# The key/value preparation of the second cross attention, moved into the second RMS norm and the routing

### What does this kernel compute?

```python
x = x + tanh(g_xattn[0]) * L0_xattn(layernorm(x), ctx_1024)     # cross attention 0
x = x + tanh(g_ffn[0])   * L0_ffn(layernorm(x))                 # RMS norm, self attention, RMS norm, top-4 of 16 experts
x = x + tanh(g_xattn[1]) * L1_xattn(layernorm(x), ctx_1024)     # cross attention 1, the one that the change takes apart
x = x + tanh(g_ffn[1])   * L1_ffn(layernorm(x))

def L1_xattn(x, y):                          # x (2, 512, 512), y = context (2, 1024, 256); 16 heads of 32
    y_main, y_dca = y[:, :-16], y[:, -16:]   # the last 16 tokens have weights of their own
    k, v = y_main @ Wk + bk, y_main @ Wv + bv
    k_dca, v_dca = split(y_dca @ Wkv_dca + bkv_dca)
    q = ln_head(x @ Wq + bq, qn_w, qn_b)     # layer norm over each head's 32 columns
    k, k_dca = ln_head(k, kn_w, kn_b), ln_head(k_dca, kn_dca_w, kn_dca_b)
    return (attn(q, k, v) + attn(q, k_dca, v_dca)) @ Wo + bo
```

### What was edited?

The front stage's key/value part becomes a function of its own, `key_values`, whose steps are called from the programs of the second RMS norm and of the routing: two prologue pieces in the first three tiles, five steps in the other tiles, one each at three places of the routing, the last 14 behind it. Its loads are issued ahead of the norm's tiles. Its stores are waited for by SyncE, ScalarE, VectorE and GpSimd before the experts begin. Low parts of the keys (`stlo`) move from VectorE to GpSimd, low parts of the context to VectorE; the stores are of one unit each instead of two. The front stage that is left makes the queries; its weights and the first turns' keys and values are loaded when the experts' matmuls are done (s_freed), and its queries as soon as each batch's four tiles are stored. The centring of the query weight stands in VectorE's program ahead of the layer norm's statistics. SBUF tensors are placed anew.

```diff
@@ -627,9 +629,7 @@
                 sp.wait_ge(s_y, y_count(0))
                 sp.dma_start(wrow[:, :], a[weight].partition_broadcast(P)).then_inc(s_rnw, 16)
                 if rows:
-                    for t in range(NT):
-                        sp.wait_ge(s_rnh, k * NT + t + 1)
-                        sp.dma_start(rows[0][t * P:(t + 1) * P, :], hslot[:, (t % 2) * D:(t % 2 + 1) * D]).then_inc(rows[1][t % 2], 16)
+                    kv["loads"](sp)
...
                     act.activation(hi[:, :, t * P:(t + 1) * P], banks[t % 2][:, :].rearrange("p (c n) -> p c n", c=KC),
                                    ACT.Copy).then_inc(s_rnhi, 1)
+                    if rows:
+                        act.dma_start(rows[0][t * P:(t + 1) * P, :], hslot[:, (t % 2) * D:(t % 2 + 1) * D]).then_inc(rows[1][t % 2], 16)
+                        if t < RMS_FIRST:
+                            kv["ACT0"](act, 2 * t)
+                            kv["ACT0"](act, 2 * t + 1)
+                        else:
+                            kv["ACT"](act, t - RMS_FIRST)
...
                     if t >= 1:
                         low(t - 1)
+                        if rows and t in (1, RMS_FIRST):
+                            kv["DVE0"](dve, t // RMS_FIRST)
+                        if rows and t > RMS_FIRST:
+                            kv["DVE"](dve, t - 1 - RMS_FIRST)
                 low(NT - 1)
+                if rows:
+                    kv["DVE"](dve, NT - 1 - RMS_FIRST)
...
+                    if rows and t >= RMS_FIRST:
+                        kv["PE"](pe, t - RMS_FIRST)
...
+            def loads(sp):
+                sp.wait_ge(s_const, CONST0)
+                sp.wait_ge(s_stash, STASH0)
+                sp.dma_start(wkvraw[:, :, :, :].rearrange("p c h d -> p c (h d)"),
+                             a["wkv"].rearrange("(c p) n -> p c n", p=P)).then_inc(s_wi, 16)
+                sp.dma_start(wdraw[:, :, :, :].rearrange("p c k d -> p c (k d)"),
+                             a["L1_xattn_Wkv_dca"].rearrange("(c p) n -> p c n", p=P)).then_inc(s_wi, 16)
+                for b in range(B):
+                    sp.dma_start(ctxraw[b][:, :, :], ctx_stash.rearrange("p (c t) -> p c t", c=VC)[:, :, b * S2:(b + 1) * S2]).then_inc(s_stash, 16)
+                sp.dma_start(bd[:, :, :].rearrange("p k d -> p (k d)"), a["L1_xattn_bkv_dca"].partition_broadcast(P)).then_inc(s_const, 16)
+                sp.dma_start(bkv[:, :, :].rearrange("p h d -> p (h d)"), a["bkv"].partition_broadcast(P)).then_inc(s_const, 16)
+                for k, name in enumerate(("qn_w", "qn_b", "kn_w", "kn_b", "kn_dca_w", "kn_dca_b")):
+                    for r in range(HPG):
+                        sp.dma_start(nw[r * HD:(r + 1) * HD, k:k + 1], a[f"L1_xattn_{name}"].unsqueeze(1)).then_inc(s_const, 16)
+                sp.dma_start(part[:, :], a["c_part"]).then_inc(s_const, 16)
...
+            def vector_prologue(dve, n):
+                state, step, centre = centring(dve)
+                state["base"] = stage["centring"]["done"]
+                if n:
+                    dve.wait_ge(s_const, CONST0 + KV_CONSTS)
+                    centre(bkv[:, :, 0:HD], wmean[:, 2 * VC * NH:(2 * VC + 1) * NH], None)
+                    centre(head_columns(bd[:, 0, :]), wmean[:, (2 * VC + 1) * NH:], None)
+                    dve.tensor_scalar(nw[:, 0:2], nw[:, 0:2], SCALE, None, ALU.mult).then_inc(s_cw, 1)
+                    stage["centring"]["done"] += state["done"]
+                    return
+                dve.wait_ge(s_wi, WI0 + 32)
...
+            def vector(dve, s):
+                state, step, _ = centring(dve)
+                state["base"] = stage["centring"]["done"]
+
+                def add(u, kind, out):
+                    o = index[(u, kind)]
+                    dve.wait_ge(s_pj, PJ0 + o + 1)
+                    return dve.tensor_tensor(out, head_columns(PJ[o % 4][:, :]), bias(u, kind), ALU.add)
+
+                u = s
+                if u < len(units):
+                    if u >= 4:
+                        dve.wait_ge(s_ft, u - 3)
+                    add(u, "k", kt[u % 4][:, :, :]).then_inc(s_add, 1)
...
+                u = s - 1
+                if 0 <= u < len(units):
+                    dve.wait_ge(s_sq, u + 1)
+                    dve.tensor_reduce(var[:, u * NH:(u + 1) * NH], sq[u % 2][:, :, :], AX.X, ALU.add).then_inc(s_var, 1)
+                    dve.wait_ge(s_dev, u + 1)
+                    dve.reciprocal(rdev[:, u * NH:(u + 1) * NH], dev[:, u * NH:(u + 1) * NH]).then_inc(s_rd, 1)
...
+            def gpsimd(pool):
+                for n, kind in enumerate(("k", "v", "dk", "dv")):
+                    raw, parts = weight(kind)
+                    pool.wait_ge(s_wh, WH0 + B + n + 1)
+                    pool.tensor_tensor(parts[1], raw, parts[0].bitcast(F32), ALU.subtract).then_inc(s_wl, 1)
+                for s in range(STEPS):
+                    u = s - 1
+                    if 0 <= u < len(units):
+                        pool.wait_ge(s_rd, u + 1)
+                        x = kt[u % 4][:, :, :]
+                        pool.tensor_tensor(x, x, rdev[:, u * NH:(u + 1) * NH].unsqueeze(2).to_broadcast(list(x.shape)),
+                                           ALU.mult).then_inc(s_nrm, 1)
+                    u = s
+                    if u < len(units) and units[u][0] == "k":
+                        n = u - B
+                        hi, lo = values_parts(n % 2)
+                        pool.wait_ge(s_vh, n + 1)
+                        pool.tensor_tensor(lo, pairs_of(vt[n % 2]), hi.bitcast(F32), ALU.subtract).then_inc(s_vl, 1)
+                    u = s - TLAG - 1
+                    if B <= u < len(units):
+                        n = u - B
+                        i = n % 2
+                        pool.wait_ge(s_fh, u + 1)
+                        if n >= 2:
+                            pool.wait_ge(s_st[i], 16 * 2 * (n // 2))
+                        pool.tensor_tensor(stlo[i][:, :, :], tt[u % 2][:, :, :], sthi[i][:, :, :].bitcast(F32), ALU.subtract).then_inc(s_fl, 1)
...
+            def tensor(pe, s):
+                u = s
+                if u < len(units):
+                    if u == 0:
+                        pe.wait_ge(s_wl, 4)
+                        pe.wait_ge(s_xlo, B)
...
+        RMS_FIRST = 3
+        kv_place = {"rms": range(0, NT - RMS_FIRST), "turned": range(5, 6), "picked": range(6, 7), "gated": range(7, 8), "after": range(8, 22)}
+
+        def kv_steps(name, engine, where):
+            for s in kv_place[where]:
+                kv[name](engine, s)
...
+                kv["stores"](sp)
+                stored(sp)
+
+            def stored(engine):
+                for i in range(2):
+                    engine.wait_ge(s_st[i], 16 * NC_T)
+                    engine.wait_ge(s_vst[i], 16 * NC_T // 2)
+
+            def gpsimd(pool):
+                kv["POOL"](pool)
+                stored(pool)
...
+                kv_steps("ACT", act, "turned")
                 act.wait_ge(s_ch, NT + 3)
                 act.activation(logit[:, :, :], logit[:, :, :], ACT.Exp).then_inc(s_ex, 1)
+                for place in ("picked", "gated", "after"):
+                    kv_steps("ACT", act, place)
+                stored(act)
...
+                kv_steps("PE", pe, "turned")
...
+                kv_steps("PE", pe, "picked")
...
+                for place in ("gated", "after"):
+                    kv_steps("PE", pe, place)
+                pe.wait_ge(s_fh, kv["units"])
...
+                kv_steps("DVE", dve, "turned")
...
+                kv_steps("DVE", dve, "picked")
...
+                kv_steps("DVE", dve, "gated")
...
+                kv_steps("DVE", dve, "after")
+                stored(dve)
...
+                dve.memset(scrap[:, 51:52], 0.0).then_inc(s_freed, 1)
...
+                pe.transpose(banks[6][:, 0:P], ident[:, :], ident[:, :]).then_inc(s_freed, 1)
...
+                sp.wait_ge(s_freed, 2)
+                sp.dma_start(wqraw[:, :, :], a["L1_xattn_Wq"].rearrange("(c p) n -> p c n", p=P)).then_inc(s_wi, 16)
+                for i in range(2):
+                    sp.wait_ge(s_st[i], 16 * NC_T)
+                    sp.wait_ge(s_vst[i], 16 * NC_T // 2)
+                for b in range(B):
+                    load_keys(sp, 0, b)
+                    load_values(sp, 0, b)
+                load_out(sp, 0)
+                for t in range(NT):
+                    i = t % SLOTS
+                    sp.wait_ge(s_fl, KVL + t + 1)
+                    sp.dma_start(zq[0, :, :, t * P:(t + 1) * P].rearrange("j p t -> p j t"), sthi[i][:, :, :].bitcast(F32)).then_inc(s_qst[i], 16)
+                    sp.dma_start(zq[1, :, :, t * P:(t + 1) * P].rearrange("j p t -> p j t"), stlo[i][:, :, :].bitcast(F32)).then_inc(s_qst[i], 16)
+                    if t % QT == QT - 1:
+                        for i in range(SLOTS):
+                            sp.wait_ge(s_qst[i], QST0[i] + 32 * (t // QT + 1))
```

(188 more changed lines are left out.)

510 lines of the change are left out of this document (207 added, 303 removed).

### What does the profiler show before the change?

One profiled execution on the slowest core, in us unless ns is written; L12 is line 12 of the kernel. 1 busy time (PEld: TensorE's weight loads), 2 busy tenths in 40 slices (PEclk: granted clock), 3 DMA queues, 4 the chain that ended last, 5 costly groups with the idle time before them and its releaser, 6 DMA issues.

```text
span 2986.4 us, 46041 instructions
## 1 busy us (share of the span) xinstructions
PE 2409.3 (81%) x14781; PEld 2001.7 (67%) x14789; DVE 1789.4 (60%) x3820; ACT 1472.2 (49%) x3029; POOL 1093.7 (37%) x1483
## 2 busy tenths in 40 slices
PE   6999999999958988889974899898057488889355
PEld 3878787878747888888863888887045376767232
DVE  3555555555544666666644554554467587878576
ACT  3444444444435666666642333332035586777543
POOL 0232323232304444444422656554454354444000
PEclk9999999999978999999985999999579799999787
DMA  3000000000000000000003455453626642331100
GB/s 107 19 18 11 7 18 18 11 7 18 0 29 11 19 18 18 18 18 18 18 11 108 154 174 176 156 175 113 185 77 219 169 99 68 80 86 64 74 8 21
DMA packets 111034, 195.02 MB, mean 65 GB/s; under 512 B 18336, under 2 KB 54432, under 8 KB 109024
## 3 DMA queue, kind: packets, MB, share of 16 engines
q1 hardware_dynamic: 97392, 159.59, 17.3%
q0 software_dynamic: 6640, 21.76, 2.2%
q10 hardware_dynamic: 6912, 12.59, 1.1%
HBM read 149.87 MB, written 44.04 MB: 65 GB/s over the span
## 4 chain that ended last, share of the span: by engine, by line
PE 66%; DVE 13%; issue 8%; ACT 7%; POOL 2%; DMA 2%; SPq 1%; DVEq 0%; ACTq 0%; POOLq 0%
PE pair L1768 8%; PE pair L535 6%; PE pair L1784 5%; PE pair L1066 5%; PE pair L1116 4%; PE pair L563 4%; PE pair L2453 4%; PE pair L496 4%; PE pair L521 3%; PE pair L1138 3%; PE pair L2436 3%; PE pair L2465 2%; PE pair L1100 2%; PE pair L552 2%; PE pair L502 2%
## 5 line engine op out<-in xcount | busy, mean ns | idle before, releaser
L433 ACT ACTIVATE x_p<-x_p,x_least 128x1024 f32<-128x1024 f32 x128 | 147.2, 1150 | 307.7 <-DVE x_least L389 307.7
L1440 POOL TENSOR_TENSOR e_w<-e_raw,e_w 128x2048 fp32r<-128x2048 f32 x48 | 220.4, 4593 | 153.7 <-ACT e_w L1406 153.6
L373 DVE TENSOR_TENSOR x_pT<-pair,x_pT 128x512 fp32r<-128x512 f32 x256 | 164.3, 684 | 121.2 <-ACT x_pT L452 121.2
L1768 PE MATMUL pair<-m_h,e_w 128*128 128x320 f32 x1536 | 229.5, 310 | 2.7 <-POOL e_w L1440 2.7
L1768 PEld LDWEIGHTS pair<-m_h,e_w 128*128 128x128 f32 x1536 | 228.0, 189 | 4.5 <-issue 3.1
L467 POOL TENSOR_TENSOR x_carry<-x_rtotal 128x1 f32<-128x1 f32 x128 | 24.9, 195 | 558.3 <-DVE x_rtotal L366 558.3
L535 PE MATMUL pair<-x_pT,x_v 128*128 128x256 f32 x1536 | 208.3, 292 | 9.2 <-DVE x_pT L373 9.2
L2365 DVE TENSOR_REDUCE z_most<-pair 128x1 f32<-128x1008 f32 x128 | 153.9, 1203 | 95.7 <-PE pair L2475 78.9
L535 PEld LDWEIGHTS pair<-x_pT,x_v 128*128 128x128 f32 x1536 | 192.7, 193 | 26.4 <-issue 18.4
L563 PE MATMUL pair<-x_kT,x_qT 128*128 128x512 f32 x768 | 207.3, 405 | 0.0
L978 ACT ACTIVATE s_p<-s_p,s_least 128x128 f32<-128x128 f32 (+3 forms) x256 | 143.6, 561 | 123.4 <-DVE s_least L888 123.4
(11 more groups left out here) (322 smaller groups left out, 6112.6 us busy)
## 6 DMA issues: line engine op xcount, KB each, us to landing
e_raw<-in_L_ffn_w SPq DMA_DIRECT2D x48, 1024.0 KB
y_rows<-hslot ACTq DMA_DIRECT2D x48, 256.0 KB, 4.6
z_v<-z_vst SPq DMA_DIRECT2D x16, 768.0 KB, 3.6
z_kS<-z_k SPq DMA_DIRECT2D x24, 512.0 KB, 10.4
z_vS<-z_v SPq DMA_DIRECT2D x8, 1536.0 KB, 6.7
f_raw<-in_L_ffn_w SPq DMA_DIRECT2D x2, 4096.0 KB, 13.5
z_qS<-z_q SPq DMA_DIRECT2D x24, 256.0 KB, 4.5
s_wraw<-in_L_ffn_wq SPq DMA_DIRECT2D x9, 512.0 KB, 4.3
```

What stands on the lines that cost most here:

```text
L373: dve.tensor_tensor(pT[1][:, keys, q * P:(q + 1) * P], TR[j][:, :].rearrange("p (k n) -> p k n", n=P), pT[0][:, keys, q * P:(q + 1) * P].b ...
L1440: pool.tensor_tensor(dst[1][:, :, :], raw[parity][:, :, :], dst[0][:, :, :].bitcast(F32), ALU.subtract).then_inc(s_lo, 1)
L1768: mm = pe.matmul(GU[m % 2][:, j * BANK:j * BANK + CAP], w[x0][:, c, m * P:(m + 1) * P], XS[s][x1][:, c, :], start=(n == 0 and c == 0), sto ...
```

### How long did it take before?

| | before |
|---|---|
| median of 3 runs | 2995.21 us (2987.34 to 2997.44) |
| profiled execution, its own time | 2988.46 us |
| its span | 2986.4 us |
| TensorE matmul busy | 2409.3 us (81%) |
| VectorE / ScalarE / GpSimd busy | 60% / 49% / 37% |
| mean granted clock of TensorE | 0.924 |
| DMA | 195.02 MB, mean 65 GB/s |
| chain that ended last, by engine | PE 66%; DVE 13%; issue 8%; ACT 7%; POOL 2%; DMA 2% |

### What was expected?

The prediction took chains of latency, not an engine at its limit, to bound the kernel. 147 us saved in the front stage less 132 us lost around norm and routing gave 15 us: from 2995 to 2980 us, range 2948 to 3010.

### What happened to the run time?

Run time went down by 1.6%.

The changed kernel takes 2943.08 us (median of 4 runs, 2938.34 to 2948.41) where the kernel before takes 2992.03 us in the same comparison: a ratio of 0.9836, 95% interval 0.981 to 0.9862, so 49 us faster.

What follows compares the result with a forecast made beforehand.

Steps and rivals of the forecast that it cites:

- the 132 us that were forecast: Norm and routing with the moved key/value part: 181 us instead of 49, a loss of 132 us.
- The front stage, said to become 65 us and 147 us shorter: Second cross attention, residual add to first score matmul: 212 us becomes 65 us, 147 us shorter.
- Centring on VectorE: Front stage: query centring, now on VectorE behind the residual add, estimated at 8 us.
- the statistics with their square root and reciprocal: Front stage: the statistics that stay there, estimated at 9 us.
- the query tiles: Front stage: eight query tiles in 13 steps, 4.5 us a tile, 2.5 us for each of five fill and drain steps: 48 us.
- the mark that the forecast used: End of the front stage: the first score matmul, at 2354.3 us in the kernel before.
- The first key/value projection, said to come 35 us after the norm's start: Norm: context and weights must land and be split before the first projection, estimated 35 us after 1557 us.
- The key/value steps at 6 us each, because stores set the pace: Norm and routing: 18 steps at 6 us, store-paced, and four of drain at 3 us: 120 us.
- the two gaps: Routing: logits and its own chain, 27 us, stay serial between steps, less 5 us of store catch-up: 22 us.
- the 16 us for drain and last store: Before the experts: four drain steps of 3 us each, and 4 us for the last store.
- The strongest way to the other side: Norm and routing: fixed order and short store rows make 18 steps take 7.5 us; loss of 12 us, 3007 us; slower 0.22.
- the 15 us forecast: Whole kernel: front stage gain of 147 us less norm and routing loss of 132 us, 15 us gained.

### Why was the prediction on the right side but too small?

The main cause of the 49 us is the move itself: the front stage gave back 147 us and the norm and routing took 106 us more, not the 132 us that were forecast, mainly because a key/value step took 4.2 us and not 6. The rest is a stall that nobody aimed at and a slower gather. Between the profiled spans (44 us apart) the front stage lost 146.8 us, the norm and routing stretch gained 105.7 us, the gather behind the experts gained 21.4 us, and the attention lost 22.6 us, 19.6 of it by two stalls of VectorE at a jump of its loop.

- **The front stage, said to become 65 us and 147 us shorter: right in size, in part by luck.** It takes 66.1 us from the residual add to VectorE's first work on scores, 146.8 us less. Centring on VectorE took 6.8 us (8 forecast), the statistics with their square root and reciprocal some 7 us (9 forecast), and the query tiles passed at 3.6 to 4.7 us (4.5 forecast). But to the first score matmul, the mark that the forecast used, it takes only 58.8 us; then VectorE waits 7.3 us for GpSimd to add the output bias to x. The change had moved these adds behind the last query tile, and no term held them. No run puts them back.
- **The first key/value projection, said to come 35 us after the norm's start: right.** It came at 1589.79 us, 33 us after 1557 us.
- **The key/value steps at 6 us each, because stores set the pace: wrong, and the step that failed.** The forecast took the 5.9 us of the old front stage, with 228 GB/s moving, for the pace of the stores, and hence had the stretch of norm and routing grow by 132 us. It grew by 105.7 us. The trace of the kernel before already shows another cause. One of its steps in the chain of waits:

```profile
2253.05 1.52 DVE hslot L2132
...
2255.42 0.76 ACT z_tt L2227
2256.18 0.68 ACT z_sthi L2234
...
2258.87 1.22 DVE hslot L2132
```

  From 2241 to 2291 us this chain holds no transfer. VectorE was busy for 39.2 us and waited 10.3 us for ScalarE's `z_sthi`, 49.5 of 50 us; the queue of SyncE waited 40.7 us for GpSimd's values to store. So VectorE and ScalarE, taking turns, set the 5.9 us, and not the stores. After the change VectorE has neither the layer norm tile nor the keys' low part in a step behind the routing; which of the two counts for more was not tested. On TensorE (its timeline) the 18 projections of the steps lie so:

```profile
1639.47 1.62 PE L1526 MATMUL pair<-z_wk,z_cT 128*128 128x512 f32 x6
...
1655.11 2.91 PE L1526 MATMUL pair<-z_wk,z_cT 128*128 128x512 f32 x6
...
1684.11 1.62 PE L1526 MATMUL pair<-z_wk,z_cT 128*128 128x512 f32 x6
```

  They begin 4.2 us apart on average (15 intervals, 63.3 us), apart from two gaps for the routing's own work, of 15.4 and 15.6 us. So the 18 steps took 76 us and not 108; the two gaps cost 22.6 us more than a step, as forecast (22 us); from the end of the last such step to the experts' first load it took 24 us, 8 more than the 16 us for drain and last store. Together with a start 2 us early that is the 26 us. Behind the routing ten steps of VectorE began 3.9 us apart (1650.66 to 1685.84 us, nine intervals), while DMA moved more than the supposed limit (bounds, us, busy us of PE, PEld, DVE, ACT, POOL, clock, DMA share, GB/s):

```profile
1660.00:1680.00 20.00, 16.74 (x81) 12.80 (x79) 11.85 (x22) 13.42 (x26) 16.51 (x15) 1.00 0.96 327
1680.00:1700.00 20.00, 9.53 (x44) 7.00 (x45) 7.47 (x13) 11.66 (x22) 14.76 (x14) 0.76 0.86 291
```

  The DMA share of the old window was 0.66: a rate that was seen was taken for a limit. At a share of 0.96 the DMA is near its limit only now; ScalarE waited for the keys' stores eight times in the stretch, 10.8 us in all.
- **The gather behind the experts: left out, +21.4 us.** The change starts 6 MB of key and value loads just as the experts' results are gathered. The gather's longest wait is 20.4 us instead of 3.9 us. With these loads held until the residual add, and nothing else changed, the kernel took 2920.12 us, and from the first gather to the end of the add it was 55.2 us again, as in the kernel before (55.5 us), instead of 74.3 us. So the fetching ahead cost 19 us of the 21.4; the other 2.6 us are the experts' last store, which took 4.6 us instead of 2.0 us, with the loads held back too (4.7 us), and no run explains them. With the operands loaded last, as before, the kernel took 2935.2 us.
- **The attention, taken as unchanged: -22.6 us.** Before, VectorE stood 8.2 and 8.5 us at the two jumps back of the attention's turn loop with its input ready; the two turns took 59.8 and 60.9 us instead of 50.5 us, 19.6 us together. In the built program, with waits and jumps counted, this loop is 306 VectorE instructions long and begins 22 instructions earlier after the change. Moving the code by 60 idle instructions in the kernel before removed the stalls (ratio 0.9935, 2969.84 us); moving it by 30 in the changed kernel brought them back (2966.74 us, turns of 58.6 and 59.5 us). Packets of instructions in that stretch fell from 18 to 9 in the first case and rose from 11 to 21 in the second. So where the loop lies in the code decides this, not what it computes: 22 instructions earlier and 60 later it did not stall, as it was and 8 later it did. The Trainium skill, page "Runtime: NRT & Kernel Launch", section "Instruction fetch mechanics", says that such an engine holds 512 instructions in two blocks of 256, and that a taken branch to a block that is no longer held forces a fetch before execution goes on. The runs agree: a loop of 306 instructions touches two blocks or three, by where it begins, and the four starts stall or not as that allows. Where exactly the stalls begin was not measured, nor how much of the 8 us is the fetch and how much its waiting beside the loads of keys.
- **The strongest way to the other side, steps of 7.5 us for a time of 3007 us,** did not come. The fixed order of the programs does make engines wait: GpSimd waited 51 us in the stretch for VectorE's reciprocals. But the steps still passed at 4.2 us.
- Some 3 us of the attention remain: each turn takes 50.0 to 50.3 us instead of 50.5 us. No run explains it.

Against the 15 us forecast the errors are 26 us (norm and routing), 23 us (attention), -21 us (gather) and 1.9 us in the last stage; that the two which were left out nearly cancel is luck. Little of the gain is due to interleaving in the narrow sense: with all 22 steps behind the routing the kernel took 2949.47 us, 8 us more by the ratios.

### What carries over to other kernels?

Before a pace is carried over, read from the chain of waits what sets it: here no transfer stood in it. A bandwidth in a busy window is a floor of what the queues can do; take it for a limit only where the DMA share is near one. Loads fetched ahead should start where no transfer on the critical path is in flight: here one wait on the residual add was worth 19 us. When a long wait goes, look at what ends next: here it was GpSimd's adds, 7.3 us. When an engine idles at a loop's jump back with its inputs ready, move its code by some tens of idle instructions before believing any comparison: a change elsewhere in its program can switch such a stall on or off and be credited with it.

### What did the runs show of the hardware that was not expected?

Idle instructions made a kernel faster: 60 memsets of one column gave 18.5 us. In the kernel before, VectorE's stalls at the jumps took 8.2 and 8.5 us while the keys of the next turn were being loaded (DMA share 0.87 in the 11 us around the first); in the changed kernel with 30 memsets they were 6.4 and 7.9 us. And bulk loads on the queue of SyncE stretched one landing of the gather from 3.9 us to 20.4 us, although both kernels gather the same 8.39 MB on a queue of its own.
